# Attention maxima turned once per batch and sent by transfer, output bias on GpSimd, new instruction orders, in a fused cross-attention and feed-forward kernel

### What does this kernel compute?

```python
x = x + tanh(g_xattn[0]) * xattn(layernorm(x), ctx, ctx, Wq, bq, Wk, bk, Wv, bv, Wo, bo)
x = x + tanh(g_ffn[0]) * ffn(layernorm(x), w1, w1_scale, w3, w3_scale, w2, w2_scale)
# xattn, per batch and head
scores = einsum('bhgqd,bhkd->bhgqk', Q, K) * 0.25
y = einsum('bhgqk,bhkd->bhgqd', softmax(scores), V);  y @ Wo + bo
# ffn
silu(x @ W1.T) * (x @ W3.T) @ W2.T
```

### What does the change do?

The maxima of all four groups of a batch are put into one tile in SBUF, turned together in 4 turns, copied by ScalarE once into a tile of 16 rows, and taken from there by four transfers of 4 rows each to below the stacked queries, which now have two buffers. The output bias leaves TensorE: GpSimd adds it to X beforehand. The stacked keys of up to four batches lie where parts of x2H and x2L come to lie later, are turned two groups at a time and copied by ScalarE twice a batch instead of four times; context tiles have four buffers, their high and low parts two. 14 matmuls on a zeroed tile stand at TensorE's start. The loop over steps is replaced by one written-out list for each of the five engines, with other orders and waits.

```diff
+NCT, NKST = 4, 4
+NWARM = 14
...
+        def kst(n):
+            s = (NBATCH - NKST + n % NKST) * P
+            return x2HL[:, :, :, s:s + P]
...
+            def max_in(n, h):
+                done = (mrow_in0, mrow_in1, mrow_in2, mrow_in3)[h]
+                sp.dma_start(r32(Qst[ROWS:ROWS + 4, n % 2, h, :]), r32(Mrow[4 * h:4 * h + 4, :])).then_inc(done, 16)
...
+            def add_out_bias(n):
+                pool.tensor_tensor(X[:, n, :], X[:, n, :], boT[:], ALU.add).then_inc(xb_ok, 1)
...
-            def k_stacked(h, bank):
-                act.activation(Kst[0:ROWS, h, :, :], bank[0:ROWS, 0:2 * P].rearrange("p (g k) -> p g k", g=2),
+            def k_stacked(n, h, bank):
+                act.activation(kst(n)[0:ROWS, :, h:h + 2, :], bank[0:ROWS, :].rearrange("p (h g k) -> p g h k", h=2, g=2),
                                ACT.Copy).then_inc(kst_ok, 1)
...
-            def max_rows(h, bank):
-                act.activation(Qst[ROWS:ROWS + 4, h, :], bank[0:4, :], ACT.Copy).then_inc(mrows, 1)
+            def max_rows(k, bank):
+                act.activation(Mrow[0:4 * PAIRS, :], bank[0:4 * PAIRS, :], ACT.Copy).then_inc(mrows, 1)
...
-                dve.tensor_reduce(MX, ps[:, 2:4, :].rearrange("p b (j g k) -> p (b j) g k", j=2, g=2),
+                dve.tensor_reduce(MX[:, :, h, :], ps[:, 2:4, :].rearrange("p b (j g k) -> p (b j) g k", j=2, g=2),
                                   AX.X, ALU.max).then_inc(max_ok, 1)
...
-            def turn_max(h, bank):
+            def turn_max(k, bank):
                 for j in range(GJ):
-                    m = turn(bank[0:4, j * P:(j + 1) * P], Mtok[:, h, j, :, :].rearrange("p g t -> p (g t)"))
+                    m = turn(bank[0:4 * PAIRS, j * P:(j + 1) * P], Mtok[:, j, :, :, :].rearrange("p h g t -> p (h g t)"))
                 m.then_inc(mT_ps, 1)
...
+            for i in range(NWARM):
+                pe.matmul(PVB, blank[:, 0:P], blank[:, 0:DM], start=True, stop=True)
...
+            pe.wait_ge(xn_ok, 1)
+            turn4(W0, xn).then_inc(xT_ps, 1)
+            pe.wait_ge(ctL_ok, 1)
+            pe.wait_ge(wpL_ok, 1)
+            project_kv(0, W2, 0)
+            project_kv(0, W2, 1)
+            pe.wait_ge(xTL_ok, 1)
+            project(W1, DM, xTH, xTL, Q0, 0)
...
+            pe.wait_ge(mrow_in0, 16)
+            pe.wait_ge(sel_in, 128)
+            scores_t(0, 0)
...
```

More of the change, by code:

```diff
@@ new lines, in _ @@
+            sp.wait_ge(mrows, 1)
+            max_in(0, 0)
+            context_in(4)
+            max_in(0, 1)
+            max_in(0, 3)
+            sp.wait_ge(ctL_ok, 3)
+            context_in(6)
+            max_in(0, 2)
+            sp.wait_ge(ctL_ok, 4)
+            context_in(7)
+            sp.wait_ge(mrows, 2)
+            max_in(1, 0)
+            max_in(1, 2)
+            max_in(1, 1)
+            max_in(1, 3)
+            context_in(5)
+            sp.wait_ge(mrows, 3)
+            max_in(2, 2)
@@ new lines, in _ @@
+            max_in(2, 0)
+            max_in(2, 1)
+            weights_in(1)
+            weights_in(0)
+            max_in(2, 3)
+            sp.wait_ge(mrows, 4)
+            max_in(3, 3)
+            max_in(3, 2)
+            max_in(3, 0)
+            weights_in(2)
+            max_in(3, 1)
+            sp.wait_ge(mrows, 5)
+            max_in(4, 0)
+            max_in(4, 3)
+            max_in(4, 1)
+            max_in(4, 2)
+            sp.wait_ge(mrows, 6)
+            max_in(5, 3)
+            max_in(5, 2)
@@ L326, in _ @@
-            for i in range(FIRST, LAST + 1):
-                step(i)
+            context_high(0)
+            pool.wait_ge(ve1_ok, 1)
+            root(0)
+            pool.wait_ge(ctH_ok, 1)
+            context_low(0)
+            pool.wait_ge(ve1_ok, 2)
+            root(1)
+            context_high(1)
+            pool.wait_ge(kv_ps, 1)
+            context_high(2)
+            pool.wait_ge(ctH_ok, 2)
+            context_low(1)
+            pool.wait_ge(ve1_ok, 3)
+            root(2)
+            pool.wait_ge(ctH_ok, 3)
@@ L538, in _ @@
-            for i in range(FIRST, LAST + 1):
-                step(i)
+            weights_high(wkv_in, KV0, Q0)
+            act.wait_ge(nb1_ok, 1)
+            normalise(0)
+            weights_high(wq_in, Q0, QH)
+            act.wait_ge(xT_ps, 1)
+            x_high(W0)
+            bias_high()
+            weights_high(wq2_in, QH, O0)
+            act.wait_ge(kv_ps, 1)
+            k_high(W2)
+            act.wait_ge(nb1_ok, 2)
+            normalise(1)
+            act.wait_ge(q_ps, 1)
+            q_high(W1)
@@ new lines, in _ @@
+            exp_full(0)
+            exp_half(0)
+            act.wait_ge(st_ps, 10)
+            exp_half(1)
+            act.wait_ge(qst_ps, 12)
+            q_stacked(2, 3, W0)
+            exp_full(1)
+            act.wait_ge(q_ps, 4)
+            q_high(W2)
+            act.wait_ge(xT_ps, 5)
+            x_high(W1)
+            k_stacked(3, 0, W0)
+            act.wait_ge(pL_ok, 7)
+            exp_full(2)
+            exp_half(2)
+            act.wait_ge(st_ps, 12)
+            exp_half(3)
@@ new lines, in _ @@
+            exp_half(0)
+            exp_full(0)
+            exp_half(1)
+            exp_full(1)
+            act.wait_ge(st_ps, 19)
+            exp_full(2)
+            exp_half(2)
+            act.wait_ge(st_ps, 20)
+            exp_half(3)
+            k_stacked(4, 2, W0)
+            act.wait_ge(pL_ok, 16)
+            exp_full(3)
+            act.wait_ge(q_ps, 5)
+            q_high(W1)
+            act.wait_ge(aT_ps, 2)
+            o_high(W0)
+            act.wait_ge(kv_ps, 6)
+            k_high(W2)
@@ new lines, in _ @@
+            q_stacked(5, 3, W0)
+            act.wait_ge(kv_ps, 7)
+            k_high(W2)
+            act.wait_ge(st_ps, 33)
+            exp_full(0)
+            exp_half(0)
+            act.wait_ge(st_ps, 34)
+            exp_half(1)
+            exp_full(1)
+            act.wait_ge(q_ps, 7)
+            q_high(W1)
+            normalise2(0)
+            act.wait_ge(st_ps, 35)
+            exp_half(2)
+            act.wait_ge(pL_ok, 31)
+            exp_full(2)
+            act.wait_ge(kst_ps, 13)
@@ new lines, in _ @@
+            exp_half(6)
+            exp_full(7)
+            act.wait_ge(xT_ps, 8)
+            x_high(W1)
+            exp_half(7)
+            act.wait_ge(st_ps, 41)
+            exp_half(0)
+            act.wait_ge(qst_ps, 28)
+            q_stacked(6, 3, W0)
+            exp_full(0)
+            act.wait_ge(st_ps, 42)
+            exp_half(1)
+            exp_full(1)
+            act.wait_ge(nb2_ok, 3)
+            normalise2(2)
+            act.wait_ge(st_ps, 43)
+            exp_half(2)
@@ new lines, in _ @@
+            exp_full(0)
+            q_stacked(7, 3, W0)
+            act.wait_ge(x2T_ps, 4)
+            x2_high(3, W1)
+            act.wait_ge(st_ps, 50)
+            exp_full(1)
+            exp_half(1)
+            act.wait_ge(st_ps, 51)
+            exp_half(2)
+            exp_full(2)
+            act.wait_ge(st_ps, 52)
+            exp_full(3)
+            act.wait_ge(aT_ps, 6)
+            o_high(W0)
+            exp_half(3)
+            act.wait_ge(st_ps, 53)
+            exp_full(4)
@@ new lines, in _ @@
+            act.wait_ge(st_ps, 58)
+            exp_full(1)
+            exp_half(1)
+            split13(1, 1, 1)
+            act.wait_ge(st_ps, 59)
+            exp_half(2)
+            act.wait_ge(pL_ok, 55)
+            exp_full(2)
+            act.wait_ge(st_ps, 60)
+            exp_full(3)
+            exp_half(3)
+            act.wait_ge(aT_ps, 7)
+            o_high(W2)
+            act.wait_ge(st_ps, 61)
+            exp_full(4)
+            exp_half(4)
+            act.wait_ge(st_ps, 62)
@@ new lines, in _ @@
+            exp_full(5)
+            exp_half(5)
+            act.wait_ge(nb2_ok, 5)
+            normalise2(4)
+            act.wait_ge(st_ps, 63)
+            exp_full(6)
+            tanh(0, 0)
+            w2_high(0, 0, 0, 0)
+            exp_half(6)
+            act.wait_ge(st_ps, 64)
+            exp_half(7)
+            x2_high(4, W0)
+            exp_full(7)
+            w2_high(0, 1, 1, 1)
+            act.wait_ge(nb2_ok, 6)
+            normalise2(5)
+            act.wait_ge(aT_ps, 8)
@@ L854, in _ @@
-            for i in range(FIRST, LAST + 1):
-                step(i)
+            statistics(0)
+            dve.wait_ge(stats1, 1)
+            mean(0)
+            dve.wait_ge(mean1, 1)
+            epsilon(0)
+            dve.wait_ge(rs1_ok, 1)
+            shift(0)
+            dve.wait_ge(wpH_ok, 1)
+            weights_low(KV0, Q0)
+            dve.wait_ge(wpH_ok, 2)
+            weights_low(Q0, QH)
+            dve.wait_ge(xTH_ok, 1)
+            x_low(W0)
+            dve.wait_ge(browH_ok, 1)
@@ new lines, in _ @@
+            bias_low()
+            dve.wait_ge(wpH_ok, 3)
+            weights_low(QH, O0)
+            statistics(1)
+            dve.wait_ge(stats1, 2)
+            mean(1)
+            dve.wait_ge(mean1, 2)
```

(467 more changed lines are left out.)

1839 lines of the change are left out of this document (1277 added, 562 removed).

### What does the profiler show before the change?

The page is one execution under the profiler, slowest core; times in us unless marked ns, Lnnn a source line. Parts: engine busy times, 40 slices in busy tenths (PEclk is TensorE's granted clock), DMA queues, the critical chain, the costliest instruction groups (busy, mean ns, idle before and its releaser), DMA issues.

```text
span 410.5 us, 6522 instructions
## 1 busy us (share of the span) xinstructions
PE 385.7 (94%) x2440; PEld 314.2 (77%) x2440; DVE 271.6 (66%) x502; ACT 227.7 (55%) x407; POOL 153.3 (37%) x127
## 2 busy tenths in 40 slices
PE   1688999999999988998999999999999999999996
PEld 0566878888888877786888888888888888888885
DVE  5777778888787797658976777745464553445434
ACT  4389999999999999534433332324142332333220
POOL 5357766778587656823633343300000000000000
PEclk9999999999999999999999999999999999999999
DMA  8706000001000030039300000000110000000002
GB/s 298 263 26 232 29 2 26 5 25 27 1 3 0 10 147 2 0 142 422 128 2 0 0 0 0 0 0 0 57 47 1 0 0 0 0 0 0 0 0 102
DMA packets 6258, 20.48 MB, mean 50 GB/s; under 512 B 699, under 2 KB 827, under 8 KB 6108
## 3 DMA queue, kind: packets, MB, share of 16 engines
q1 hardware_dynamic: 5804, 19.40, 12.7%
q10 hardware_dynamic: 432, 0.79, 0.5%
HBM read 18.08 MB, written 2.10 MB: 49 GB/s over the span
## 4 chain that ended last, share of the span: by engine, by line
PE 52%; DVE 1%; issue 0%
PE ps L864 17%; PE ps L866 17%; PE ps L865 17%; DVE X L661 1%; DVE w13L L655 0%
## 5 line engine op out<-in xcount | busy, mean ns | idle before, releaser
L864 PE MATMUL ps<-x2H,w13H 128*128 128x512 f32 x224 | 89.0, 397 | 0.0
L866 PE MATMUL ps<-x2H,w13L 128*128 128x512 f32 x224 | 88.5, 395 | 0.0
L865 PE MATMUL ps<-x2L,w13H 128*128 128x512 f32 x224 | 88.4, 395 | 0.0
L267 POOL TENSOR_TENSOR PL<-E,PH 128x512 f16<-128x512 f32 x64 | 74.3, 1168 | 34.9 <-ACT PH L380 34.8
L400 ACT ACTIVATE T<-ps 128x512 f32<-128x512 f32 x28 | 16.7, 598 | 78.3 <-PE ps L866 78.3
L278 POOL TENSOR_TENSOR wres<-wres,gsc 128x1536 f32<-128x1536 f32 x14 | 42.1, 3005 | 47.7 <-DVE hf L674 47.7
L408 ACT ACTIVATE hH<-hf 128x512 fp32r<-128x512 f32 x28 | 17.7, 632 | 67.3 <-DVE hf L674 67.3
L866 PEld LDWEIGHTS ps<-x2H,w13L 128*128 128x128 f32 x224 | 42.0, 187 | 10.3
L865 PEld LDWEIGHTS ps<-x2L,w13H 128*128 128x128 f32 x224 | 42.0, 187 | 9.9
L864 PEld LDWEIGHTS ps<-x2H,w13H 128*128 128x128 f32 x224 | 42.0, 188 | 9.8
L667 DVE SCALAR_TENSOR_TENSOR A<-T,ps 128x512 f32<-128x512 f32 x28 | 19.2, 685 | 44.9 <-ACT T L400 44.9
(11 more groups left out here) (111 smaller groups left out, 743.5 us busy)
## 6 DMA issues: line engine op xcount, KB each, us to landing
wres<-in_wff SPq DMA_DIRECT2D x14, 768.0 KB, 7.4
X<-in_x SPq DMA_DIRECT2D x8, 256.0 KB, 10.5
ct<-in_ctxt SPq DMA_DIRECT2D x7, 256.0 KB, 2.6
raw<-in_wproj SPq DMA_DIRECT2D x3, 512.0 KB, 5.2
out<-X SPq DMA_DIRECT2D x6, 256.0 KB, 2.1
raw<-in_wproj SPq DMA_DIRECT2D x1, 1024.0 KB, 9.3
out<-X ACTq DMA_DIRECT2D x2, 256.0 KB, 2.1
ct<-in_ctxt ACTq DMA_DIRECT2D x1, 256.0 KB, 3.5
```

The costliest lines, as they stand in the source:

```text
L267: pool.tensor_tensor(PL[:, g % NL, :], E[:, g % NE, :], PH[:, g, :], ALU.subtract).then_inc(pL_ok, 1)
L864: pe.matmul(out_ap, aH, bH, start=start, stop=False)
L865: pe.matmul(out_ap, aH, bL, start=False, stop=False)
L866: return pe.matmul(out_ap, aL, bH, start=False, stop=stop)
```

### How long did it take before?

| | us |
|---|---|
| median of 3 runs (lowest, highest) | 412.5 (411.53, 412.53) |
| the profiled execution: time, span | 412.3, 410.5 |
| PE busy (TensorE matmul) | 385.7, 94% of the span, 2440 matmuls |
| DVE (VectorE) busy | 271.6, 66%, 502 instructions |
| ACT (ScalarE) busy | 227.7, 55%, 407 instructions |
| POOL (GpSimd) busy | 153.3, 37%, 127 instructions |

### What was predicted before the run?

It took TensorE and ScalarE, both full in mid-attention, as the bound, with TensorE bounding the sum: 412.5 - 9.7 (less work) - 3.4 (start) = 399.4 us. It forecast 399.5 us, range 391 to 407.

### Faster or slower?

Change in run time: -5.0%.

The changed kernel takes 391.63 us (391.02 to 392.98, 4 runs) against 412.11 us before (411.53 to 412.53, 4 runs): ratio 0.9504, 95% interval 0.9485 to 0.9522, 20.5 us faster. The profiled execution took 391.85 us with a span of 390.1 us.

What follows compares the result with a forecast made beforehand.

Steps and rivals of the forecast that it cites:

- 9.7 us for less work: Attention, TensorE: three of four groups of turns and one bias matmul leave each batch, 1.2 us in each of 8.
- 3.4 us at the start: Start: 2.4 us from 12 matmuls at the faster level, perhaps 1 us more from keys first.
- The fast end it gave, 392 us: Whole kernel: the time falls down to 392 us if ScalarE's relief counts in full.
- ScalarE's relief at 16.8 us: Attention, ScalarE: three copies of maxima fewer and larger key copies save 2.1 us a batch, as much as 16.8 us.
- Both engines are full: Mid-attention, 100 to 120 us: TensorE busy 19.72 us, ScalarE 19.50; the 20 us batch period falls only as both fall.
- 0.33 us for four turns: Attention, TensorE: four turns of maxima take 0.33 us from their start to the next matmul's.
- Matmuls on zeros bring the faster level: Start: 12 matmuls of 512 columns step at 0.23 us instead of 0.43, saving 2.4 us.
- Keys first: Start: TensorE is busy only 6.17 of 10 us from 10 us on; keys fill a part, perhaps 1 us more.
- The feed-forward keeps its work: Feed-forward: its work stays as it was, with no gain put into the sum.
- On the other side: Attention: maxima's copy and transfer leave about 2 us open in 8 batches, no start gain: 419 us; slower 0.08.

Runs made afterwards that it cites:

- another run with zeros: The changed kernel, its 14 matmuls on zeros kept, with 24 more ScalarE copies of 4 x 512, three in each batch, into an unread spare tile: 401.90 us.

### Why the time fell by 20.5 us, and where the prediction stood

**The main cause** is less work on two engines that were both nearly full in the attention, ScalarE first and TensorE right behind: 11.6 of the 20.5 us. With the old orders kept, 32 short copies in place of full ones (13.5 us off ScalarE) gave 6.3 us; 96 turns and 8 bias matmuls fewer (7.6 us off TensorE) gave 1.3 us; both together gave 11.6 us, 412.18 to 400.56. That is more than the sum, since the second engine's cut only pays when the first has been relieved. The period of a batch tells the same: 18.46 us before, 17.70 and 18.32 with either cut, 16.9 with both. From the other side, 24 copies (14.0 us) put back onto ScalarE in the changed kernel cost 10.3 us, and 7.6 us of matmuls on top cost 6.0; neither engine was full in the middle of these two runs (17.9 to 18.6 of 20 us), so waits in the lists are part of that price. The other 9 us of the 20.5 (400.6 to 391.6) come with the rest of the change: about 6 us at the start, 1 to 2 in the middle and 1 to 2 in the tail, by the times at which the kernels have done the same amount of their common matmuls (start: the first 15 us of that work; middle: from 15 to 95; tail: from 95 to 145, where the feed-forward is mixed in).

**The prediction's sum** was 9.7 us for less work, on TensorE as the engine that bounds, and 3.4 us at the start: 399.5 us. Direction right, gain too small by 7.5 us: 1.9 of them in less work (11.6 against 9.7), the others in what comes with the rest of the change (9 against 3.4). The fast end it gave, 392 us, lies next to the measured 391.6 by luck: it counted ScalarE's relief at 16.8 us, where less work on both engines gave 11.6, and knew nothing of most of the start and the tail. Point by point:

- *Both engines are full, so the period of a batch, 20 us, falls only as far as both do.* Right, and the runs show both halves of it: 1.3 and 6.3 us alone, 11.6 together. It isn't a strict minimum, though, since either cut alone still gave something, and the period was 18.46 us; 20 us was the window.
- *Less work is worth 9.7 us as TensorE bounds the sum, up to 16.8 if TensorE's busy time hides waits for ScalarE.* The size was off: 11.6 us were measured in the old orders. The 9.7 had two errors. It took 0.33 us for four turns from one instance; the usual distance between turns is 0.06 us, so four take 0.24, and the matmuls removed are 7.6 us, not 9.7: that 9.7 came near 11.6 is partly luck. And it read TensorE's 19.72 busy of 20 us as 19.72 of work. Counted by distances between starts, the matmuls from 100 to 120 us before are 18.0 us (16.4 that both kernels have, 1.5 of maxima and bias): 2.0 us were hidden in a busy figure that counts each matmul's way through the array (0.39 us of one where the next starts 0.23 later). Some 0.9 of it was slack that could be filled: with short copies the same window holds 18.9 us of matmuls. ScalarE's 19.50 was the harder bound. The Trainium skill, page "Perfetto Trace Analysis", section "Identifying the Most-Contended Engine", says that matmul busy time is a poor measure, occupancy a fair one for the other engines. This trace agrees, with the 1.3 us against 6.3.
- *Matmuls on zeros bring the faster level and save 2.4 us at the start.* This step failed. They do bring the level, but the kernel without them took 392.02 us beside 391.63. Without zeros, the first key and query matmuls step at the 1.2 GHz pace (0.42 us per 512 columns) from 8.54 to 11.70 us, when the engine had been idle to 7.53; with them, TensorE does the keys sooner and then waits for VectorE's low part of x, 1.47 us in the kernel after and 0.70 in another run with zeros. There its first projections ended 0.77 us sooner than without zeros, and 0.13 us of that were left at the first turns of queries, which wait for VectorE either way. The granted clock reads 1.00 in either case, so the level is seen only in the distances.
- *Keys first bring perhaps 1 us.* Mis-sized: the lead after the first 15 us of common matmul work is about 7 us, 6 of it not found with less work alone. The traces show how it can come about. VectorE's list before, from 7 us on:

```profile
7.37 0.21 DVE L578 TENSOR_SCALAR nb<-mv,rs 128x1 f32<-128x1 f32 x1 [0.44 <-POOL rs L254]
10.16 0.69 DVE L569 BATCH_NORM_STATS2 st<-X 128x6 f32<-128x512 f32 x1 [2.58 <-DMA X<-in_x]
10.77 1.21 DVE L557 TENSOR_TENSOR WpL<-raw,WpH 128x1024 fp32r<-128x1024 f32 x1
11.89 0.17 DVE L572 BATCH_NORM_AGGREGATE mv<-st 128x2 f32<-128x6 f32 x1
11.99 1.19 DVE L557 TENSOR_TENSOR WpL<-raw,WpH 128x1024 fp32r<-128x1024 f32 x1
13.09 0.68 DVE L581 TENSOR_TENSOR xTL<-ps,xTH 128x512 fp32r<-128x512 f32 x1
```

It waits 2.58 us for the second batch of X, with two weight parts behind it, and TensorE stood for the low part of x until 13.83. After:

```profile
6.65 1.77 DVE L1080 TENSOR_TENSOR WpL<-raw,WpH 128x1024 fp32r<-128x1024 f32 x1 [0.33 <-ACT WpH L571]
9.10 1.23 DVE L1080 TENSOR_TENSOR WpL<-raw,WpH 128x1024 fp32r<-128x1024 f32 x1 [0.68 <-ACT WpH L571]
10.24 0.68 DVE L1103 TENSOR_TENSOR xTL<-ps,xTH 128x512 fp32r<-128x512 f32 x1
```

The weights come first, the second batch's statistics later; TensorE has keys to do from 8.56 us on. That this order of VectorE's list is what gives the lead is read from the traces; it was not tried by itself.
- *The feed-forward keeps its work.* Right for its dense part: the lead stays 20.4 us from 145 us of common work on. But the tail of the attention, which the sum left out, gave about 4 us, 2.8 of them with less work alone. There ScalarE was busy 19.75 of the 20 us before, and TensorE fell short:

```profile
140.00:160.00 20.00, 17.78 (x190) 14.70 (x186) 16.14 (x45) 19.75 (x40) 11.00 (x11) 1.00 0.21 80
```

- *On the other side, the transfer of the maxima could stay open by 2 us in each batch.* It came only once, and TensorE's next start was then some 0.3 us late: the chain of work that ended last in the kernel after holds one such transfer, the first below (start, duration), and TensorE's list of waits to 230 us names none; its longest are the other three (total, times, longest):

```profile
58.82 2.29 DMA Qst<-Mrow
```

```profile
PE ps L1863 <- DVE Ktok L1073: 1.8, 1, 1.8
PE ps L1774 <- DVE Mtok L1149: 1.6, 3, 0.8
PE ps L1767 <- DVE xTL L1103: 1.5, 1, 1.5
```

Two steps failed thus: the choice of TensorE as the one bound, where ScalarE's relief had to come first, and the start taken as a matter of the clock, 3.4 us, where the matmuls on zeros brought no time that can be told and about 6 us came with the rest of the change. What remains open is how these 6 us, and the 1 to 2 each of the middle and the tail, are shared among the keys held ahead, the buffers, the transfers and the lists.

### What carries over to other kernels?

When two engines are both full in a stage, price a change by what it takes from each and expect the cuts to pay more together than singly (here 11.6 us against 6.3 and 1.3); rank them by ScalarE's occupancy and by TensorE's distances between starts, not by matmul busy time. Look at the first batch by itself: there the lists and their first waits can matter as much as the clock, and a faster clock is worth nothing while the next operand is late. To see where time was won after a reordering, compare when each kernel has done the same amount of common work.

### What did the runs show that was not expected?

A ScalarE copy costs by columns and hardly by rows: 16 x 512 took 578 ns, 4 x 512 took 586, 4 x 8 took 164. Matmuls on zeros ahead of the first real ones changed the pace from 0.42 to 0.23 us per 512 columns, and the time not at all (392.02 without, 391.63 with).
